# Branch on the score bound: usual form as fall-through, channel mix in both forms, GpSimd's roots ahead of a small store

### Which function is being tuned?

```python
def attn(h, Wq, bq, Wk, bk, Wv, bv):           # h: 4 x 4096 x 1024, 8 heads of 128
    q, k, v = h @ Wq + bq, h @ Wk + bk, h @ Wv + bv        # each to (b, n, 8, 128)
    scores = einsum('bngh,bmgh->bnmg', q, k) / sqrt(1024)
    probs = softmax(scores, axis=-1)           # over the heads g
    return einsum('bnmg,bmgh->bngh', probs, v)

def ffn(x, W_r, W_k, W_v, mu_r, mu_k):
    xp = x shifted by one row
    xr, xk = mu_r * x + (1 - mu_r) * xp, mu_k * x + (1 - mu_k) * xp
    return sigmoid(xr @ W_r.T) * (square(relu(xk @ W_k.T)) @ W_v.T)

x = x + attn(layernorm(x), ...)
x = x + ffn(layernorm(x), ...)
```

### What was edited?

On ScalarE and VectorE the branch is turned round: the test is for a flag of zero, the usual form comes first and the checked one in the else part. The channel mix becomes a function and is emitted in both parts, each behind its form of attention. On GpSimd the roots come ahead of the store of the last queries. The computation is the same.

```diff
 # act_program
-        e.wait_ge(s_flag, 1)
-        over = e.alloc_register("over_scalar")
-        e.reg_load(over, flag[0:1, 0:1])
-        with e.If_ne(over, 0):
-            attention(True)
-        with e.Else():
-            attention(False)
-
...
-        norm2("H")
-        turn2_evict("H")
...
+        def channel_mix():
+            norm2("H")
+            turn2_evict("H")
...
+        e.wait_ge(s_flag, 1)
+        over = e.alloc_register("over_scalar")
+        e.reg_load(over, flag[0:1, 0:1])
+        with e.If_eq(over, 0):
+            attention(False)
+            channel_mix()
+        with e.Else():
+            attention(True)
+            channel_mix()
 # dve_program
-        with e.If_ne(over, 0):
-            attention(True)
-        with e.Else():
-            attention(False)
...
+        def channel_mix():
+            add2("H")
...
+        with e.If_eq(over, 0):
+            attention(False)
+            channel_mix()
+        with e.Else():
+            attention(True)
+            channel_mix()
 # pool_program
         rstd_of(8, 8, 0, 16)
+        e.wait_ge(s_dr, use["O",] + 1)
+        e.tensor_tensor(frp[:], frs[:], expo[:], op=OP.pow).then_inc(s_pw, 1)
         e.wait_ge(s_dr, use["QM",] + 1)
         with nc.allow_non_contiguous_dma(reason="eight bytes a head, once"):
             e.dma_start(bass.AP(qd, 2048, [[NH * NQ, 128], [NQ, 8], [1, 4]]),
                         ap(qsm, 0, [[4, 8], [1, 4]])).then_inc(d_qm, 16)
-        e.wait_ge(s_dr, use["O",] + 1)
-        e.tensor_tensor(frp[:], frs[:], expo[:], op=OP.pow).then_inc(s_pw, 1)
```

More of the change, by code:

```diff
@@ L722, in sigm @@
                          AF.Sigmoid).then_inc(s_sg, 1)
-        norm2("H")
-        turn2_evict("H")
[L726 to L745, removed]
+        def channel_mix():
+            norm2("H")
+            turn2_evict("H")
+            norm2(0)
+            turn2_evict(0)
+            norm2(1)
+            turn2_evict(1)
+            norm2(2)
+            norm2(3)
+            for c in range(8):
+                nxt, nx2 = c + 1, c + 2
+                for dj in range(8):
+                    relu(c, dj)
+                    if dj >= 1:
+                        square(c, dj - 1)
+                    if nxt < 8 and dj in (1, 3):
+                        turn2_evict(2 * nxt + dj // 2)
+                square(c, 7)
+                for i in range(4):
+                    sigm(c, i)
+                for i in range(4):
+                    if nx2 < 8 and i in (0, 2):
+                        norm2(2 * nx2 + i // 2)
+        e.wait_ge(s_flag, 1)
[7 more added lines that the diff above has]
+            channel_mix()
     def dve_program(e):
@@ L928, in attention @@
                     scale(b - 1, 0)
-        e.wait_ge(s_flag, 1)
-        over = e.alloc_register("over_vector")
-        e.reg_load(over, flag[0:1, 0:1])
-        with e.If_ne(over, 0):
-            attention(True)
-        with e.Else():
-            attention(False)
         def add2(t):
@@ L997, in v_out @@
                 e.tensor_tensor(xx[:, 512:1024], xx[:, 512:1024], ft[1][:], op=OP.add).then_inc(s_fin, 1)
[L999 to L1023, removed]
+        def channel_mix():
+            add2("H")
+            add2(0)
+            add2(1)
+            nbias2("H")
+            e.wait_ge(s_cx, 2 * NIT)
+            e.wait_ge(d_ca, 16 * (SEGS - 1 - NSL))
+            e.tensor_copy(cxo[:, 4 * W:8 * W], psap(3072, [[512, 2], [1, 2 * W]])).then_inc(s_ed, 1)
+            nbias2(0)
+            nbias2(1)
+            mix(0)
+            add2(2)
+            add2(3)
+            nbias2(2)
+            nbias2(3)
+            for c in range(8):
+                nxt, nx2 = c + 1, c + 2
+                if nxt < 8:
+                    mix(nxt)
+                for i in range(4):
+                    if nx2 < 8 and i in (0, 2):
+                        add2(2 * nx2 + i // 2)
+                for i in range(4):
+                    v_out(c, i)
+                    if nx2 < 8 and i in (0, 2):
+                        nbias2(2 * nx2 + i // 2)
+        e.wait_ge(s_flag, 1)
+        over = e.alloc_register("over_vector")
+        e.reg_load(over, flag[0:1, 0:1])
+        with e.If_eq(over, 0):
[4 more added lines that the diff above has]
+            channel_mix()
     def pool_program(e):
```

### What did one profiled run look like?

How to read it: one execution, slowest core, us unless ns; L and a number is a source line. 1 busy time by engine, 2 the same in 40 slices (tenths; PEclk the granted TensorE clock), 3 DMA queues, 4 the chain that set the end, 5 groups by cost and what they waited for, 6 DMA issues and landing times.

```text
span 1270.8 us, 23163 instructions; the slowest of 8 cores (1256.0 to 1270.8 us)
## 1 busy us (share of the span) xinstructions
PE 1034.7 (81%) x7446; PEld 701.7 (55%) x7530; DVE 870.5 (68%) x917; ACT 902.5 (71%) x1190; POOL 59.5 (5%) x97
## 2 busy tenths in 40 slices
PE   4884787889987888888788898876788737999998
PEld 2452355555555665666565665665566535555554
DVE  5312466555579878788978777799798956665763
ACT  3553567777778898888889888998899834455542
POOL 2001000000000000000000000000000010000000
PEclk9897999999999999999999999999899968999999
DMA  9846056411136346548876623459465360344401
GB/s 284 268 38 64 6 123 131 102 54 50 43 97 155 84 102 83 102 86 143 137 107 71 113 48 67 65 80 256 66 149 105 68 155 1 100 131 130 138 35 67
DMA packets 110982, 130.39 MB, mean 103 GB/s; under 512 B 80304, under 2 KB 93760, under 8 KB 109904
## 3 DMA queue, kind: packets, MB, share of 16 engines
q1 hardware_dynamic: 106560, 97.36, 34.6%
q0 software_dynamic: 4304, 31.52, 13.5%
HBM read 82.64 MB, written 52.50 MB: 106 GB/s over the span
## 4 chain that ended last, share of the span: by engine, by line
PE 45%; ACT 17%; DVE 14%; issue 12%; DMA 6%; SPq 3%; POOL 1%; ACTq 1%; another core or an unknown queue 0%; DVEq 0%; POOLq 0%
PE ps L320 11%; ACT eg L609 10%; PE ps L313 9%; PE ps L395 7%; PE ps L413 7%; PE ps L490 4%; DMA qsl<-qd 3%; DVE eg L884 3%; PE ps L479 2%; PE ps L468 2%; DVE xr L979 2%; DVE xk L972 2%; DVE d L867 2%; SPq L1142 2%; DVE d L872 2%
## 5 line engine op out<-in xcount | busy, mean ns | idle before, releaser
L609 ACT ACTIVATE eg<-ps 128x912 bf16<-128x912 f32 x576 | 514.8, 932 | 25.8 <-PE ps L395 19.3
L395 PE MATMUL ps<-qsl,kT 128*128 128x228 bf16 x2304 | 321.4, 264 | 105.3 <-ACT eg L609 74.5
L395 PEld LDWEIGHTS ps<-qsl,kT 128*128 128x128 bf16 x2304 | 200.7, 98 | 200.4 <-issue 167.9
L413 PE MATMUL ps<-eg,vN 128*128 128x228 bf16 x2304 | 308.7, 265 | 2.7 <-DVE cxo L893 2.7
L884 DVE TENSOR_TENSOR eg<-eg,rr 128x3648 bf16<-128x3648 bf16 x144 | 295.1, 2050 | 7.2 <-ACT rr L620 7.2
L867 DVE TENSOR_TENSOR d<-eg 128x1824 bf16<-128x1824 bf16 x144 | 159.0, 1104 | 144.5 <-ACT eg L609 144.4
L413 PEld LDWEIGHTS ps<-eg,vN 128*128 128x128 bf16 x2304 | 227.5, 99 | 10.2 <-issue 3.1
L313 PE MATMUL ps<-wv,xnT 128*128 128x512 bf16 x502 | 122.8, 385 | 19.5 <-ACT eg L609 13.7
L320 PE MATMUL ps<-xnT,wk 128*128 128x512 bf16 x486 | 114.1, 388 | 24.6 <-ACT eg L609 15.1
L320 PEld LDWEIGHTS ps<-xnT,wk 128*128 128x128 bf16 x512 | 49.1, 99 | 83.3 <-issue 31.3
L877 DVE TENSOR_TENSOR den<-d 128x912 f32<-128x912 bf16 x72 | 79.8, 1108 | 12.3 <-DVE d L872 12.1
(11 more groups left out here) (100 smaller groups left out, 832.3 us busy)
## 6 DMA issues: line engine op xcount, KB each, us to landing
ctxd<-cxo POOLq DMA_DIRECT2D x27, 912.0 KB, 8.0
qsl<-qd SPq DMA_DIRECT2D x34, 456.0 KB, 6.9
xt<-x SPq DMA_DIRECT2D x24, 512.0 KB, 5.1
x<-x SPq DMA_DIRECT2D x17, 512.0 KB, 6.6
ctxd<-cxo SPq DMA_DIRECT2D x9, 912.0 KB, 5.0
out<-x SPq DMA_DIRECT2D x16, 512.0 KB, 2.7
cxi<-ctxd SPq DMA_DIRECT2D x9, 512.0 KB
xs<-x SPq DMA_DIRECT2D x8, 512.0 KB, 12.5
```

What stands on the lines that cost most here:

```text
L395: r = e.matmul(ps[:, o:o + W], kT[blk % 2][:, g * 1024 + kk * 128:g * 1024 + kk * 128 + 128], qsl[:, (s % 2) * GW + g * W:(s % 2) * GW + ( ...
L413: r = e.matmul(ps[:, o:o + W], vN[blk % 2][:, kk * D + g * 128:kk * D + g * 128 + 128], src[:, (m % 2) * GW + g * W:(m % 2) * GW + (g + 1) ...
L609: e.activation(eg[(n // 2) % RING][:, o:o + 4 * W], psap((u % 2) * 1024, [[512, 2], [1, 2 * W]]), AF.Exp, scale=1.0 / 32.0).then_inc(s_dr, 1)
```

### What were the times without the change?

| | |
|---|---|
| median of 3 runs | 1272.03 us (1271.89 to 1275.28) |
| profiled execution: its own time, its span | 1272.34 us, 1270.8 us |
| spans of the 8 cores | 1256.0 to 1270.8 us |
| busy: PE, PEld, DVE, ACT, POOL | 81%, 55%, 68%, 71%, 5% |
| chain that ended last | PE 45%, ACT 17%, DVE 14%, issue 12%, DMA 6% |

### What happened to the run time?

Faster: a run takes 0.56% less time than it did.

With the change the kernel takes 1267.79 us (median) against 1274.38 us for the kernel before, timed again beside it. The ratio is 0.9944, 95% interval 0.9923 to 0.9965: 7.1 us faster, between 4.5 and 9.8. The forecast was 10.4 us.

The account below looks back on a forecast made before the run. It took TensorE and ScalarE together as the bound, though neither works in the gap: 1272.0 - 10.9 (wait) + 0.5 (loading, comparing, fetching on) - 1.5 (clock) + 1.5 (end jump) = 1261.6 us, between 1258 and 1268.

Parts of the forecast that it names:

- the gap passes to the end whole: At the branch before the first exponential: ScalarE's 10.90 us gap should shorten the kernel fully, since later attention work hangs on it.
- I take away 10.9 us: At the branch after the flag is known: the usual form as fall-through removes ScalarE's wait, 10.9 us.
- moving them gives nothing: GpSimd's roots ahead of the last queries' store: no gain unless the store's work stretched the roots' 5.46 us.
- only keeps a jump from standing between the phases: Channel mix in both forms, behind attention: merely avoids a jump there; no gain of its own counted.
- The jump at the end: Program end: the moved jump costs only what exceeds VectorE's 3 us lead; far shorter fetch expected, 1.5 us added.
- The forecast's other side: Program end and branch: end jump takes 11 us, 8 behind the last store; fall-through waits some 3 us; about 1272 us.
- The clock: TensorE around and behind the gap: shorter pause, so less of its 5.97 us of work at low clock, 1.5 us saved.

### Why the forecast had the way right and the size nearly half too large

**The main cause.** In the kernel before, ScalarE and VectorE jumped across the unrolled checked form to reach the usual one, and their code came in only then. ScalarE stood for 3.8 to 12.4 us by core, 6.06 in the mean, and four packets of code arrived after the flag. With the usual form as fall-through ScalarE stands 0.2 us at most, and no such packet arrives. With the branch turned round and nothing else changed (the mix still common code, with the jump now ahead of it, and the store still ahead of the roots) the mean span of the eight cores fell from 1264.2 to 1258.9 us, by 5.4 ± 0.4 before rounding. Copying the mix into both arms took away 2.5 ± 0.6 us more, and moving the store behind the roots gave 1.6 ± 0.6 back; together, before rounding, these are the 6.2 us that the change gained in mean span (the change was timed in another series than the other three kernels). The forecast argued that the gap passes to the end whole. It nearly does: two kernels with the roots ahead of the store, one with the old branch and mix and one with the new, differ by 11.0 us of ScalarE's wait and by 10.9 ± 0.6 us of mean span, of which 1.3 us are a table load told below. A part is lost again where ScalarE, no longer held at the branch, waits for the statistics of the next two tiles of x, 0.9 to 3.3 us on seven of the eight cores; with the old branch no core waits there. The Trainium skill, page "Runtime: NRT & Kernel Launch", section "Instruction fetch mechanics", says that a taken branch out of the fetched window waits for a DMA of the target; the packets in the trace agree.

**The term that was mis-sized: "I take away 10.9 us".** That was the wait of core 4, the slowest core of one execution and the one with the longest wait of all. The other cores waited less, and when the wait goes, another core is the slowest. The time stood 9.4 us above the mean span of the cores before and 9.2 after (averages over the timed executions: 1273.6 and 1264.2, 1267.2 and 1258.0), so the mean wait, 6.0 us, is the better price. The branch alone bears this out: turned round with nothing else changed it gave 5.4 ± 0.4 us in mean span and 5.9 in time (3.3 to 8.5), where the forecast had 10.4. The whole change gained 6.2 ± 0.4 us in mean span and 7.1 in time. The measured 1267.79 us lies only 0.2 us inside the stated range, and two terms that the forecast put at nothing, told next, worked against each other: that part was luck. Of the 6.2 us between 1261.6 and 1267.79, 2.4 are the kernel before, which took 1274.38 us beside the change and 1272.03 when the forecast was made.

**The step that failed: "moving them gives nothing".** For the roots that held: they began 0.1 to 0.2 us behind their input and took 5.46 us before, 5.44 after. But moving them ahead of the store also moves the store, from 90 to 92 us to 104 to 106 us, just ahead of the loads of two tiles of x. These landed in 14.7 to 18.3 us instead of 8.1 to 12.6 before the change and 5.8 to 8.8 with the store held back further, and VectorE's first statistics came at 124.5 us in the mean instead of 115 to 118. With the store put back, or held until x is used (both kernels together), the mean span is 1.9 ± 0.5 us shorter than with the change. The move alone, with the old branch, cost 4.6 ± 0.5 us of mean span, because the code that the jump waits for is delayed as well (11.07 us instead of 6.06).

**A second step that failed: the mix in both forms "only keeps a jump from standing between the phases".** It also takes away a load of ScalarE's table, 1.28 us, in front of the first norm; in the kernel before it stands in the chain that ended last, and TensorE waits for that norm. Where the mix is common code the load is there, with a jump ahead of it or without; where the mix stands in the branch it is not. With the mix as common code behind the new branch the mean span was 2.5 ± 0.6 us longer than with the mix in both arms, the store ahead of the roots in both kernels: this load is 1.28 us of it, and ScalarE's longer idle time ahead of the load, 2.2 us in the mean against 1.0 where no jump stands, is 1.2 us. The kernel before had no jump there, so against it the mix in both arms takes away the load alone. The Trainium skill, page "ScalarE activation tables: per-element evaluation and per-set limits", section "Table sets in the compiler and the runtime", says that the back end places table loads per block; these kernels agree.

**The jump at the end.** I had added 1.5 us for it. VectorE's last operation ends 3.0 us ahead of the span's end with and without it, and the time of the profiled execution is 1.5 us above the span in both kernels, so it cost nothing that shows. The forecast's other side, a jump of 11 us there, falls with it.

**The clock.** I had counted 1.5 us for less work at the low clock. Around and behind the gap the granted clock of the slowest core was 0.65 and 0.55 before, 0.87 and 1.00 after, so TensorE spends less of the stretch at 1.2 GHz and more at 2.4; what this gave was not isolated. For the branch turned alone the traces give -6.0 us of wait and +1.2 us for the jump that then stands ahead of the mix, -4.8 of the measured -5.4 ± 0.4; the 0.6 us left over is of the size that the clock may have, and hardly beyond the error.

**Still open.** Loading the two tiles of x earlier let the statistics follow 1.0 us behind the flag, but the flag came 4.7 us later, and the mean span was 1.5 ± 0.7 us longer than with the change; what delayed the flag was not found.

### What carries over to other kernels?

Let the likely form of a branch fall through, and price a jump on every core rather than on the slowest one: the wait for its code differed between cores and grew with the small transfers beside it. When the order of two operations is swapped, look at both: the one that moves back may carry a transfer of many small pieces into somebody else's load. A common block behind a branch can cost a table load that a copy of it in each arm does not.

### What did the runs show that I had not expected?

- The same kind of jump over unrolled code left ScalarE idle for 3.8 to 12.4 us amid the query stores and x loads, 5.0 to 16.2 us with the store of small pieces beside them, and VectorE 0.5 to 1.7 us at the end of the attention, amid 138 GB/s in large packets.
- A store of 8 KB in pieces of eight bytes takes GpSimd 1.07 us to issue and 9 to 20 us to land, and loads of 2 x 512 KB beside it took 14.7 to 18.3 us instead of 5.8 to 8.8.
- A table load of 1.28 us stands at the start of the common block behind a branch, while the same block inside the usual arm needs none.
